# Graph attention with layer norm on one core: mean and variance read by ScalarE, softmax row sums by ScalarE's accumulator

### What does this kernel compute?

```python
def _gat_layer(x, W, a_src, a_dst, b, src, dst, n_nodes):
    h = x @ W
    e = leaky_relu((h @ a_src)[src] + (h @ a_dst)[dst], 0.2)
    w = exp(e - segment_max(e, dst)[dst])
    alpha = w / segment_sum(w, dst)[dst]      # second network: / (sum + 1e-16)
    return segment_sum(h[src] * alpha[:, None], dst) + b

def _layernorm(x, eps=1e-05):
    return (x - mean(x)) / sqrt(var(x) + eps)

x = _layernorm(x + gat2(relu(gat1(x))))       # first network, with self loops
x = _layernorm(x + gat4(elu(gat3(x))))        # second network
```

### What was edited?

The two VectorE operations behind `bn_aggr` go: the variance plus epsilon times -0.5, and the negated mean. ScalarE computes both from `mv` itself, in two more operations a norm that stand between the logarithm and the first exponential; the logarithm reads the variance with epsilon as its bias. The softmax exponential of kinds A, B and D writes its row sum (`accum_out`), and their VectorE reduction goes.

```diff
                 for r, m, n, q, s_aggr in some:
                     if k == 0:
-                        act.wait_ge(s[s_var], n + 1)
-                        nc.scalar.activation(r[:, 1:2], r[:, 0:1], ACT.Ln, scale=-2.0).then_inc(s[q], 1)
+                        act.wait_ge(s[s_aggr], n + 1)
+                        nc.scalar.activation(r[:, 1:2], m[:, 1:2], ACT.Ln, bias=ln_const[:, 1:2]).then_inc(s[q], 1)
+                        nc.scalar.activation(r[:, 0:1], m[:, 1:2], ACT.Identity, bias=ln_const[:, 2:3], scale=-0.5).then_inc(s[q], 1)
+                        nc.scalar.activation(r[:, 7:8], m[:, 0:1], ACT.Copy, scale=-1.0).then_inc(s[q], 1)
                         continue
-                    act.wait_ge(s[q], 6 * n + k)
+                    act.wait_ge(s[q], 8 * n + (1 if k == 1 else k + 2))
...
-                        nc.scalar.activation(r[:, 6:7], r[:, 5:6], ACT.Copy, scale=m[:, 0:1]).then_inc(s[q], 1)
+                        nc.scalar.activation(r[:, 6:7], r[:, 5:6], ACT.Copy, scale=r[:, 7:8]).then_inc(s[q], 1)
...
-                        nc.scalar.activation(ex[b][:, 0:m], lk[b][:, 0:m], ACT.Exp, bias=top[b][:, 0:1]).then_inc(s["expo"], 1)
+                        nc.scalar.activation(ex[b][:, 0:m], lk[b][:, 0:m], ACT.Exp, bias=top[b][:, 0:1],
+                                             accum_out=zs[b][:, 0:1]).then_inc(s["expo"], 1)
...
-                    else:
-                        nc.vector.tensor_reduce(zs[zb][:, 0:1], ex[zb][:, 0:zm], AX.X, ALU.add).then_inc(s["z"], 1)
...
-            def moments(x, n, st_, m, r, q_stat, q_aggr, q_var):
+            def moments(x, n, st_, m, q_stat, q_aggr):
...
                 nc.vector.bn_aggr(m[:, :], st_[:, :, :]).then_inc(s[q_aggr], 1)
-                dve.wait_ge(s[q_aggr], n + 1)
-                nc.vector.tensor_scalar(r[:, 0:1], m[:, 1:2], EPS, -0.5, ALU.add, ALU.mult)
-                nc.vector.tensor_scalar(m[:, 0:1], m[:, 0:1], -1.0, None, ALU.mult).then_inc(s[q_var], 1)
```

More of the change, by code:

```diff
@@ L325, in fast_path @@
         ident = sb("f_ident", [P, P])
-        three_halves = sb("f_three_halves", [P, 1])
+        ln_const = sb("f_ln_const", [P, 3])
         bias_hl = sb("bias_hl", [P, WW], F32R)
@@ L408, in fast_path @@
                  "evac_dve", "evac_act", "logit", "summed", "masked", "leaky", "top", "expo", "z", "z_eps", "rz", "alpha", "scaled", "acc", "agg",
-                 "stat", "aggr", "var", "x1", "wsum", "stat2", "aggr2", "var2", "out2", "relu", "elu", "y",
+                 "stat", "aggr", "x1", "wsum", "stat2", "aggr2", "out2", "relu", "elu", "y",
                  "ready", "chain", "chain2", "const", "p_edge", "p_iota", "p_hot", "p_hist", "p_class", "p_tall", "p_tallf", "p_base", "p_diag",
@@ L726, in deviations @@
             def deviations(some, k):
-                for r, m, n, q, s_var in some:
+                for r, m, n, q, s_aggr in some:
                     if k == 0:
-                        act.wait_ge(s[s_var], n + 1)
-                        nc.scalar.activation(r[:, 1:2], r[:, 0:1], ACT.Ln, scale=-2.0).then_inc(s[q], 1)
+                        act.wait_ge(s[s_aggr], n + 1)
+                        nc.scalar.activation(r[:, 1:2], m[:, 1:2], ACT.Ln, bias=ln_const[:, 1:2]).then_inc(s[q], 1)
+                        nc.scalar.activation(r[:, 0:1], m[:, 1:2], ACT.Identity, bias=ln_const[:, 2:3], scale=-0.5).then_inc(s[q], 1)
+                        nc.scalar.activation(r[:, 7:8], m[:, 0:1], ACT.Copy, scale=-1.0).then_inc(s[q], 1)
                         continue
-                    act.wait_ge(s[q], 6 * n + k)
+                    act.wait_ge(s[q], 8 * n + (1 if k == 1 else k + 2))
                     if k == 1:
@@ L739, in deviations @@
                     if k == 3:
-                        nc.scalar.activation(r[:, 4:5], r[:, 3:4], ACT.Identity, bias=three_halves[:, :], scale=r[:, 0:1]).then_inc(s[q], 1)
+                        nc.scalar.activation(r[:, 4:5], r[:, 3:4], ACT.Identity, bias=ln_const[:, 0:1], scale=r[:, 0:1]).then_inc(s[q], 1)
                     if k == 4:
@@ L758, in scalar_program @@
                     n = it.no["ln"]
-                    some.append((rs[n % 4], mv[n % 4], n, "chain", "var"))
+                    some.append((rs[n % 4], mv[n % 4], n, "chain", "aggr"))
                 it = item(g + 1)
@@ L762, in scalar_program @@
                     n = it.no["pl"]
-                    some.append((rs2[n % 4], mv2[n % 4], n, "chain2", "var2"))
+                    some.append((rs2[n % 4], mv2[n % 4], n, "chain2", "aggr2"))
                 deviations(some, 0)
@@ L772, in scalar_program @@
                 if it is not None and "ln" in it.no:
-                    act.wait_ge(s["chain"], 6 * it.no["ln"] + 6)
+                    act.wait_ge(s["chain"], 8 * it.no["ln"] + 8)
                     r = rs[it.no["ln"] % 4]
@@ L803, in scalar_program @@
                     n = it.no["pl"]
-                    act.wait_ge(s["chain2"], 6 * n + 6)
+                    act.wait_ge(s["chain2"], 8 * n + 8)
                     x = wide[it.buf["w"]]
@@ L989, in soften @@
                 if z is not None:
-                    dve.wait_ge(s["z"], zn + 1)
                     zw = 8 if z.kind == "C" else 1
+                    if z.kind == "C":
+                        dve.wait_ge(s["z"], n_of(z, "C") + 1)
                     if z.kind in "CD":
@@ L1275, in vector_program @@
                 nc.vector.memset(bias[i][:, D:D + 4], 0.0)
-            nc.vector.memset(three_halves[:, :], 1.5)
+            for i, v in enumerate((1.5, EPS, -0.5 * EPS)):
+                nc.vector.memset(ln_const[:, i:i + 1], v)
             nc.vector.memset(bias_f[:, :], 0.0).then_inc(s["const"], 1)
@@ L1305, in vector_program @@
                     dve.wait_ge(s["agg"], it.no["agg"] + 1)
-                    moments(acc[it.buf["agg"]], n, st[n % 4], mv[n % 4], rs[n % 4], "stat", "aggr", "var")
+                    moments(acc[it.buf["agg"]], n, st[n % 4], mv[n % 4], "stat", "aggr")
                 it = item(g + 2)
@@ L1319, in vector_program @@
                     dve.wait_ge(s["wsum"], n + 1)
-                    moments(x, n, st2[n % 4], mv2[n % 4], rs2[n % 4], "stat2", "aggr2", "var2")
+                    moments(x, n, st2[n % 4], mv2[n % 4], "stat2", "aggr2")
                 it = item(g)
```

### What does the profiler show before the change?

One profiled execution on the slowest core, in us unless ns is written; L12 is line 12 of the kernel. 1 busy time (PEld: TensorE's weight loads), 2 busy tenths in 40 slices (PEclk: granted clock), 3 DMA queues, 4 the chain that ended last, 5 costly groups with the idle time before them and its releaser, 6 DMA issues.

```text
span 2123.5 us, 30056 instructions
## 1 busy us (share of the span) xinstructions
PE 1770.6 (83%) x10392; PEld 1745.2 (82%) x10392; DVE 1461.5 (69%) x3429; ACT 787.2 (37%) x2008; POOL 863.8 (41%) x845
## 2 busy tenths in 40 slices
PE   5999999999899999999999999979987798850000
PEld 4989999999899999999999999979987788840000
DVE  6864465433244455888888888778576878868995
ACT  1111111111111111444444676535453455554664
POOL 0017676771321232333433343334233533137773
PEclk9999999999999999999999999989988899965555
DMA  4437745544553464777777789879566765458995
GB/s 148 130 98 157 145 152 165 156 135 122 187 200 120 127 224 156 228 230 236 230 237 226 240 303 313 295 271 325 211 229 195 234 200 164 151 163 278 353 364 202
DMA packets 130868, 440.68 MB, mean 208 GB/s; under 512 B 25802, under 2 KB 25819, under 8 KB 130707
## 3 DMA queue, kind: packets, MB, share of 16 engines
q0 software_dynamic: 54944, 231.30, 34.1%
q1 hardware_dynamic: 74754, 204.62, 29.4%
q10 hardware_dynamic: 1008, 2.75, 0.4%
HBM read 297.10 MB, written 141.48 MB: 207 GB/s over the span
## 4 chain that ended last, share of the span: by engine, by line
PE 71%; DVE 16%; ACT 4%; issue 3%; DMA 3%; POOL 1%; DVEq 0%; ACTq 0%; POOLq 0%
PE psum L867 65%; PE psum L843 4%; DVE acc L1068 3%; DVE ring L1051 2%; DVE acc L1066 2%; ACT xone L780 1%; POOL ring L599 1%; PE psum L872 1%; DVE t_lo L941 1%; DMA ring<-h,pairs 1%; DVE xone L1096 1%; DVE st L1075 1%; DVE acc L1054 1%; DVE st L1076 1%; DVE t_lo L939 1%
## 5 line engine op out<-in xcount | busy, mean ns | idle before, releaser
L867 PE MATMUL psum<-w_hi,t_hi 128*128 128x384 f32 (+4 forms) x2988 | 1032.8, 346 | 67.5 <-DVE t_lo L941 28.8
L867 PE MATMUL psum<-w_hi,t_lo 128*128 128x384 f32 (+4 forms) x2988 | 1015.4, 340 | 0.0
L867 PE MATMUL psum<-w_lo,t_hi 128*128 128x384 f32 (+4 forms) x2988 | 1013.7, 339 | 0.0
L867 PEld LDWEIGHTS psum<-w_hi,t_hi 128*128 128x128 f32 x2988 | 576.4, 193 | 76.7 <-DVE t_lo L941 31.8
L867 PEld LDWEIGHTS psum<-w_lo,t_hi 128*128 128x128 f32 x2988 | 576.0, 193 | 0.0
L867 PEld LDWEIGHTS psum<-w_hi,t_lo 128*128 128x128 f32 x2988 | 575.1, 192 | 0.0
L951 DVE TENSOR_TENSOR hrow<-psum,bias 128x384 f32<-128x384 f32 (+1 forms) x316 | 173.1, 556 | 367.1 <-PE psum L867 362.8
L685 ACT ACTIVATE t_hi<-psum 128x384 fp32r<-128x384 f32 x356 | 154.6, 486 | 446.5 <-PE psum L867 269.2
L681 ACT CAST t_hi<-xrow 128x768 fp32r<-128x768 f32 x79 | 65.9, 835 | 441.3 <-PE psum L867 441.3
L599 POOL DMA_INDIRECT ring<-h,pairs x180 | 180.8, 1005 | 118.9 <-issue 58.6
L1068 DVE SCALAR_TENSOR_TENSOR acc<-ring,al,acc 128x768 f32<-128x768 f32 x219 | 223.5, 1021 | 7.7
(11 more groups left out here) (194 smaller groups left out, 1996.8 us busy)
## 6 DMA issues: line engine op xcount, KB each, us to landing
h<-hrow SPq DMA_DIRECT2D x190, 385.0 KB, 4.1
ring<-h SPq DMA_DIRECT2D x79, 385.0 KB, 5.9
xrow<-in_xt SPq DMA_DIRECT2D x76, 384.0 KB, 3.9
h<-hrow SPq DMA_DIRECT2D x50, 388.0 KB, 5.0
x<-xone SPq DMA_DIRECT2D x40, 384.0 KB, 6.1
xrow<-x SPq DMA_DIRECT2D x40, 384.0 KB, 6.6
raw<-in_L_gnn_W SPq DMA_DIRECT2D x24, 384.0 KB, 5.2
ring<-h,pairs POOLq DMA_INDIRECT x180, 6.5
```

What stands on the lines that cost most here:

```text
L867: ins = nc.tensor.matmul(ps_h[q % 2][:, half, c0:c1], a_[q % 2][:, k, :], b_[i][:, k, half * HC + c0:half * HC + c1], start=start, stop=stop)
```

### How long did it take before?

| | |
|---|---|
| time, median of 3 | 2121.17 us (2120.78 to 2122.67) |
| profiled execution, its time | 2125.18 us |
| profiled execution, its span | 2123.5 us |
| PE busy | 1770.6 us (83%) |
| DVE busy | 1461.5 us (69%), 3429 instructions |
| ACT busy | 787.2 us (37%), 2008 instructions |
| POOL busy | 863.8 us (41%) |
| chain that ended last, by engine | PE 71%, DVE 16%, ACT 4%, issue 3%, DMA 3%, POOL 1% |

### What was expected?

TensorE was taken as the bound to about 1250 us, then in D ScalarE's chain after short steps and VectorE in the others. Terms of -1, -5 and -1 us sum to -7 us: 2114 us, 8 in 10 between 2103 and 2123.

### Faster or slower?

The kernel needs nearly the same time, 0.35% less.

| | before | after |
|---|---|---|
| time, median of 6 runs each | 2121.35 us | 2114.86 us |
| ratio | | 0.9965, 95% interval 0.9955 to 0.9975 |
| profiled execution: time, span | 2125.18, 2123.5 us | 2114.62, 2112.3 us |
| DVE busy, instructions | 1461.5 us, 3429 | 1410.4 us, 2991 |
| ACT busy, instructions | 787.2 us, 2008 | 843.7 us, 2448 |

The account below looks back on a forecast made before the run.

Parts of the forecast that it names:

- Where TensorE is full, VectorE's relief is worth nothing: Up to about 1250 us: TensorE is the bound, 293.5 busy of 300 us, so shorter VectorE work gains nothing.
- After a short step VectorE waits for ScalarE, and this loop stays as it is (-0.05 us, 18 times): In D, after a tile without softmax: ScalarE's chain sets the 3.47 us loop; about -0.05 us each, -1 us in all.
- Some 12 steps of D are bound by VectorE alone and give 0.4 us each, 5 us: D's other steps: 0.25 us of scalars and mostly 0.19 us of sum count in full, -5 us in all.
- Ahead of D another 1 us: Tiles between 1500 and 1890 us, where TensorE has holes: perhaps -1 us, as most hide behind TensorE.
- DMA at 0.98 in D may hold some back: In D, the last 200 us: DMA, at 0.98, may hold back part of the gain; no size given.
- The way to a slower kernel, an exponential dearer by 0.3 us: Accumulating exponential costs 0.3 us or more, not 0.1; loop grows about 0.25 us in some 22 tiles: 2126 us; slower 0.14.

### Why was the prediction right, and what was wrong inside it?

2114 us was forecast, with 2103 to 2123 us as the range and faster as the likeliest outcome (0.52); 2114.86 us was measured, against 2121.35 us before. The main cause of the gain: in D, the last stage (220 us, its last 200 without TensorE), the loop between VectorE and ScalarE got shorter (-3.4 of D's -4.5 us). There, behind a tile without softmax, VectorE waits for the next tile's exponential, which ScalarE reaches only after the norm of the tile before. What shortened the loop is the row sum that the exponential now writes itself: with that alone and the norm as before the kernel took 2116.1 us against 2120.7 us, and D, apart from the step that waits for its first gathers, became 4.4 us shorter, 3.2 us of it in this loop. With both parts in D alone the kernel took 2116.2 us against 2120.7 us, and D itself, from its first `bn_aggr` to its last, went from 220.4 to 215.9 us. About 3 us more came ahead of D (2117.1 against 2120.2 us with the change in A and B alone).

- *Where TensorE is full, VectorE's relief is worth nothing.* The traces agree: between 950 and 1250 us TensorE was busy for 293.54 us in both, and VectorE for 256.0, then 243.8 us.
- *After a short step VectorE waits for ScalarE, and this loop stays as it is (-0.05 us, 18 times).* The mechanism was right, and shown: with ScalarE's two added operations done twice in D the kernel took 2120.9 us, and a pair of a short and a long step 7.78 instead of 7.50 us. **This term was mis-sized:** 17 such pairs gave -3.4 us where -1 us was forecast. The chain gained 0.12 us instead of 0.05 us (3.50 to 3.38 us): up to the exponential it is even (3.00 against 2.98 us, forecast 0.05 us longer), behind it 0.10 us shorter (forecast 0.09). And what the prediction had not at all, the multiply that makes alpha gained 0.19 us. It had fallen on GpSimd's issue of the output store; 10 of 22 such multiplies took 0.40 to 0.43 us before and another 0.31 us, against 0.23 us; with the change a single one took over 0.3 us, so nine pairs gained by it, some 1.7 us. With that multiply alone put in a form that the store doesn't slow, and nothing of the change, the kernel took 2117.0 us against 2120.2 us.
- *Some 12 steps of D are bound by VectorE alone and give 0.4 us each, 5 us.* The price was about right (0.48 us where both parts act), **the number was wrong**: 5 steps, 2.2 us in all. Most long steps belong to the pairs above and wait for the exponential.
- *What was left out:* two runs of plain tiles in D, 10 steps, in which ScalarE is the bound. There a norm takes 2.93 instead of 2.70 us, and the change costs 1.1 us. Another 0.5 us is lost behind the last `bn_aggr`, where the last norm still goes through ScalarE.
- *Ahead of D another 1 us.* It was about 3 us; the interval of the ratio (0.9972 to 0.9990) starts at 2 us. The traces place it behind 1237 us: from the 7000th matmul to the last, three traces with the change ahead of D took 641.0, 641.1 and 642.0 us, two with none of it there 645.0 and 645.5 us (a third, that of before, 650.5 us), and the two with one part of it 644.8 and 644.9 us. Up to that matmul, where TensorE is full, the changed ones were no faster (1237.9 to 1238.5 against 1235.3 to 1237.1 us). Which part brings it stays open: the timed parts less their gain in D leave 1.7 us for the norm's part (mean and variance) and 0.1 us for the softmax's (the row sums), each unsure by about 2 us.
- *DMA at 0.98 in D may hold some back.* It held back little: D got 4.5 us shorter with DMA still at 0.98, and a single wait for a gather came up, of 0.85 us.
- *The way to a slower kernel, an exponential dearer by 0.3 us.* It didn't come: the accumulation is an instruction of 0.19 us that overlaps the exponential, and from the exponential's start to the sum's reader it is 0.40 us, where the exponential and VectorE's reduction had taken 0.50 us.

So the sum of -7 us met -6.5 us partly by luck, with errors that offset: the loop was taken 2.4 us too small and the part ahead of D 2 us, the steps bound by VectorE 2.8 us too large, and the 1.6 us that the change costs in plain steps and at the end were missing. Taken one by one, the two parts of the change differ in D: with the softmax's part (the row sums) alone D became shorter by as much as with both (without the step that waits for D's first gathers it took 196.2 us, against 200.7 us), with the norm's part (mean and variance) alone by next to nothing (200.5 us): in the pairs the two operations that VectorE lost came back on ScalarE's side of the same chain, and the 1.5 us that the steps bound by VectorE gained were lost in the plain ones and the pairs.

### What carries over to other kernels?

Work that moves from one engine to another is worth what it does to the loop between the two: take one period of it, from one repeated instruction to the next, and write down the chain in both forms. Sort the steps by which engine ends each of them before one multiplies by a count; one shape of step says nothing on its neighbours, and a few plain tiles in a row can turn the bound over. And where two traces differ in a stretch that should be equal, run the unchanged stretch once more before one explains it.

### What did the runs show of the hardware?

- A tensor-scalar multiply of 128x2 elements on VectorE takes 0.23 us, and 0.42 to 0.43 us when it starts 0.52 us behind the start of an indirect DMA's issue on GpSimd, which takes 0.98 us; at 0.42 us it was never slow. It is held until shortly before the issue ends: begun at 0.49 us it took 0.455 us, at 0.65 us 0.31 us and at 0.69 us 0.25 us, and so each time it ended some 0.95 us behind the issue's start. The tensor-tensor form took 0.16 us wherever it fell. The Trainium skill, page "SBUF — State Buffer", section "Who interferes with whom", says that a tensor-scalar operation can run in a mode that takes the port pair shared with GpSimd, that whoever issues first has the pair for the whole instruction and blocks the other, and that a tensor-tensor operation has no such mode, though with both inputs in SBUF it contends with GpSimd's reads. The case agrees on the two forms, with 0.43 against 0.16 us, but not on the whole instruction: multiplies begun up to 0.47 us behind the issue's start ran in 0.23 us while it went on. That the ports are the reason, no run here shows.
- `accum_out` on ScalarE is a second instruction, `ACTIVATION_READ_ACCUMULATOR`, of 0.19 us; it starts 0.18 us behind the start of the exponential, and VectorE's next operation starts 0.03 us behind its end.
- ScalarE's operations on one element a row took 0.20 us with constants, 0.29 us with one operand in memory and 0.39 us with two, and independent ones started 0.20 and 0.19 us apart, so two more cost 0.28 us on the chain. The Trainium skill, page "ScalarE: Activation LUTs", section "What ACT_TABLE_LOAD costs", has 186 ns plus about 93 ns for each such operand, and an overlap of about 93 ns between neighbours; the rows agree.
